# One head of a product-key memory layer moved from gathered rows to the dense form over all key pairs

## What was changed

Heads 5, 6 and 7 are dense and heads 0 to 4 gathered. A sequence has 48 dense groups for its 32 steps, so that steps work on one group and on two in turn (`groups_at`); the second one comes at the end of a step. VectorE does the first group of a step before the attention's pieces, not after them. The turned scores and codes of all three dense heads go into the free half of the PSUM bank of the gathered sums, and the waits that kept the front layers off their earlier place are gone. The units are ordered anew. The constant `RUN` equals `SEQS`.

```diff
-GATHERED = 6
+GATHERED = 5
...
-UNITS = [HEAD_B, 0, 1, 2, 3, HEAD_A, 4, 5]
-SUMS_AT = {0: 0, 1: 1, 2: 2, 3: 3, 4: 4, 6: 5}
-DIAGONALS_AT = {0: 1, 1: 2, 2: 3, 3: 4, 5: 5, 7: 0}
+UNITS = [D_THIRD, 0, 1, D_FIRST, 2, 3, D_SECOND, 4]
+SUMS_AT = {0: 0, 1: 1, 3: 2, 4: 3, 6: 4}
+DIAGONALS_AT = {0: 1, 1: 2, 3: 3, 4: 4, 7: 0}
...
+UNIT_GROUPS = DENSE * GROUPS
+def groups_at(step):
+    return range(step * UNIT_GROUPS // FRONT_STEPS, (step + 1) * UNIT_GROUPS // FRONT_STEPS)
...
-        code_ps = {HEAD_B: front_b, HEAD_A: front_a}
+        code_ps = kv_ps[:, 256:512]
...
@@ ScalarE, a step
                         back(i, u, step)
-                        dense(i, u * STEPS + step)
+                        dense_first(i, u * STEPS + step)
                         select(i + 1, u, step)
                         unit_diagonals(i, u, step)
                         front(i + 2, u * STEPS + step)
+                        dense_second(i, u * STEPS + step)
...
@@ TensorE, the front layers and codes
-                    if not isinstance(s, int) or s > 0:
-                        pe.wait_ge(codeT_ready, (s - 1) * DENSE + 1)
-                        hold(pe, s)
                     pe.wait_ge(pT_ready, s + 1)
...
-                    if not isinstance(s, int) or s > 0:
-                        pe.wait_ge(codeT_ready, s * DENSE)
-                        hold(pe, s)
                     transpose_norm(s, 4, xn[:, :])
...
+                    count = code_count(s, h)
+                    pe.wait_ge(score_code_ready, count)
+                    hold(pe, s)
+                    if not isinstance(count, int) or count > 1:
+                        pe.wait_ge(codeT_ready, count - 1)
+                        hold(pe, s)
+                    nc.tensor.transpose(code_ps[:, 0:TOK], key_score[:, :, :].rearrange("p a k -> p (a k)"), ident)
...
@@ TensorE, a step
                         step_start(i, u, step)
-                        dense_pairs(i, u * STEPS + step)
+                        dense_first(i, u * STEPS + step)
                         step_end(i, u, step)
                         front(i + 2, u * STEPS + step)
+                        dense_second(i, u * STEPS + step)
...
+            def dense_second(s, step):
+                for q in groups_at(step)[1:]:
+                    if not_last(s) or q < UNIT_GROUPS - GROUPS:
+                        dense_pairs(s, q)
+                    if not_last(s) or q <= UNIT_GROUPS - GROUPS:
+                        dense_sum_before(s, q)
```

More of the change, by code:

```diff
@@ L37 @@
 SEQS, TOK, DIM = 128, 128, 64
+RUN = SEQS
 GRAMS = (2, 3, 4)
@@ L63 @@
 NOT_RANKED = 64
-HEAD_A, HEAD_B = GATHERED, GATHERED + 1
-UNITS = [HEAD_B, 0, 1, 2, 3, HEAD_A, 4, 5]
-SUMS_AT = {0: 0, 1: 1, 2: 2, 3: 3, 4: 4, 6: 5}
-DIAGONALS_AT = {0: 1, 1: 2, 2: 3, 3: 4, 5: 5, 7: 0}
+D_FIRST, D_SECOND, D_THIRD = GATHERED, GATHERED + 1, GATHERED + 2
+UNITS = [D_THIRD, 0, 1, D_FIRST, 2, 3, D_SECOND, 4]
+SUMS_AT = {0: 0, 1: 1, 3: 2, 4: 3, 6: 4}
+DIAGONALS_AT = {0: 1, 1: 2, 3: 3, 4: 4, 7: 0}
+DENSE_AT = [u for u, h in enumerate(UNITS) if h >= GATHERED]
+UNIT_GROUPS = DENSE * GROUPS
+def groups_at(step):
+    return range(step * UNIT_GROUPS // FRONT_STEPS, (step + 1) * UNIT_GROUPS // FRONT_STEPS)
 C_ID, C_CAUSAL, C_BLOCK, C_IOTA, C_GRAM, C_PART, C_EPS = 0, 128, 256, 320, 320 + PAIRS, 323 + PAIRS, 324 + PAIRS
@@ L305, in tower @@
         pair_ps_ready, pair_exp_ready, pair_weight_ready = sem("pair_ps_ready"), sem("pair_exp_ready"), sem("pair_weight_ready")
-        dense_done, dense_set = [sem("dense_done_a"), sem("dense_done_b")], sem("dense_set")
+        dense_done, dense_set = [sem(f"dense_done{d}") for d in range(DENSE)], sem("dense_set")
         tables_loaded, y_ps_ready = sem("tables_loaded"), sem("y_ps_ready")
@@ L353, in store @@
                 sp.dma_start(out[bass.ds(s, 1), :, :].rearrange("a t d -> t (a d)"), out_sb[:, :]).then_inc(out_stored, 16)
-            with sp.Fori(0, SEQS) as s:
+            with sp.Fori(0, RUN) as s:
                 store(s)
-            sp.wait_ge(out_stored, 16 * SEQS)
+            sp.wait_ge(out_stored, 16 * RUN)
             sp.wait_ge(experts_stored, 16)
@@ L390, in _ @@
             token_rows(2)
-            with pool.Fori(0, SEQS - 2) as i:
+            with pool.Fori(0, RUN - 2) as i:
                 for h in range(GATHERED):
@@ L398, in _, with dense_head, group_count, not_last @@
             for h in range(GATHERED):
[L399 to L415, removed]
+                pool.wait_ge(kv_done, (RUN - 2) * GATHERED + h + 1)
+                head_rows(RUN - 1, h)
+            pool.wait_ge(emb_loaded, 48 * (RUN + 1))
+            pool.wait_ge(expert_arrived, 16 * (RUN + 1))
+        def dense_head(s, q):
+            return (q // GROUPS, s, q % GROUPS) if q < (DENSE - 1) * GROUPS else (DENSE - 1, s + 1, q % GROUPS)
+        def group_count(s, q):
+            return s * UNIT_GROUPS + q + GROUPS + 1
+        def not_last(s):
+            return not isinstance(s, int) or s < RUN - 1
+        def code_count(s, h):
+            return s * DENSE + [UNITS[u] for u in DENSE_AT].index(h) + 1
         class Kv:
@@ L555, in codes @@
                 if h >= GATHERED:
-                    act.wait_ge(code_ps_ready, s * DENSE + (h == HEAD_A) + 1)
+                    act.wait_ge(code_ps_ready, code_count(s, h))
                     hold(act, s)
-                    copy(scoreT[:, h - GATHERED, :], code_ps[h][:, 0:TOK])
-                    copy(codeT[:, h - GATHERED, :], code_ps[h][:, TOK:2 * TOK]).then_inc(codeT_ready, 1)
+                    copy(scoreT[:, h - GATHERED, :], code_ps[:, 0:TOK])
+                    copy(codeT[:, h - GATHERED, :], code_ps[:, TOK:2 * TOK]).then_inc(codeT_ready, 1)
             def dense(s, t):
@@ L565, in dense, with dense_first @@
                 nc.scalar.activation(pair_exp[:, t % 2, :], pair_ps[t % 2][:, 0:GROUP_COLS], ACT.Exp).then_inc(pair_exp_ready, 1)
+            def dense_first(s, step):
+                q = groups_at(step)[0]
+                if not_last(s) or q < UNIT_GROUPS - GROUPS:
+                    dense(s, q)
+            def dense_second(s, step):
+                for q in groups_at(step)[1:]:
+                    if not_last(s) or q < UNIT_GROUPS - GROUPS:
+                        dense(s, q)
             def diagonals(s, h, step, steps=STEPS):
@@ L606, in unit_diagonals @@
                     elif not last_seq:
-                        act.wait_ge(kv_done, s * GATHERED + GATHERED - 1)
+                        act.wait_ge(kv_done, s * GATHERED + GATHERED)
                         hold(act, s)
@@ L622, in _ @@
             diagonals(0, 0, 0, steps=1)
-            for t in range(GROUPS, 2 * GROUPS):
+            for t in range(UNIT_GROUPS - GROUPS, UNIT_GROUPS):
                 dense(-1, t)
-            with act.Fori(0, SEQS - 2) as i:
+            with act.Fori(0, RUN - 2) as i:
                 for u in range(HEADS):
@@ L637, in _ @@
                     if u > 0 and step == 0:
[L638 to L642, removed]
+                        codes(RUN - 1, u)
+                    back(RUN - 2, u, step)
+                    dense_first(RUN - 2, u * STEPS + step)
+                    select(RUN - 1, u, step)
+                    unit_diagonals(RUN - 2, u, step)
+                    dense_second(RUN - 2, u * STEPS + step)
             for u in range(HEADS):
                 for step in range(STEPS):
[L645 to L648, removed]
+                    back(RUN - 1, u, step)
+                    dense_first(RUN - 1, u * STEPS + step)
+                    unit_diagonals(RUN - 1, u, step, last_seq=True)
+                    dense_second(RUN - 1, u * STEPS + step)
         @block.vector
@@ L1011, in _ @@
             body(0)
-            with dve.Fori(1, SEQS - 2) as i:
+            with dve.Fori(1, RUN - 2) as i:
                 body(i)
@@ L1015, in _ @@
                 for step in range(STEPS):
[L1016 to L1019, removed]
+                    select(RUN - 1, u, step)
+                    dense_first(RUN - 2, u * STEPS + step)
+                    backs(RUN - 2, u, step)
+                    dense_second(RUN - 2, u * STEPS + step)
+            out_free(RUN - 2)
             carry()
@@ L1022, in _ @@
                 for step in range(STEPS):
[L1023 to L1027, removed]
+                    dense_first(RUN - 1, u * STEPS + step)
+                    backs(RUN - 1, u, step)
+                    dense_second(RUN - 1, u * STEPS + step)
+            out_free(RUN - 1)
+            back_end(RUN - 1)
         @block.tensor
@@ L1151, in codes @@
                 if h >= GATHERED:
-                    pe.wait_ge(score_code_ready, s * DENSE + (h == HEAD_A) + 1)
+                    count = code_count(s, h)
+                    pe.wait_ge(score_code_ready, count)
                     hold(pe, s)
-                    nc.tensor.transpose(code_ps[h][:, 0:TOK], key_score[:, :, :].rearrange("p a k -> p (a k)"), ident)
```

(70 more changed lines are left out.)

## The computation

```python
def _pk(x, Wq_pk, pk_keys):
    ...
    sim = jnp.einsum('pbnhd,pkhd->pbnhk', q, pk_keys)
    scores, idx = jax.lax.top_k(sim, 16)
    idx0 = idx[0]
    idx1 = idx[1] * 64
    index = (idx0[..., :, None] + idx1[..., None, :]).reshape(b, n, 8, 256)
    score = (scores[0][..., :, None] + scores[1][..., None, :]).reshape(b, n, 8, 256)
    final_scores, pk_idx = jax.lax.top_k(score, 16)
    final_indices = jnp.take_along_axis(index, pk_idx, axis=-1)
    return (jax.nn.softmax(final_scores, axis=-1), final_indices)
...
k = jnp.einsum('bnhk,bnhkd->bnhd', kv_scores, keys_table[ind])
v = jnp.einsum('bnhk,bnhkd->bnhd', kv_scores, values_table[ind])
sim = jnp.einsum('bihd,bjhd->bhij', q, k)          # causal softmax attention over k, v
...
return out @ Wo
```

## The kernel as it stood

| | of the span |
|---|---|
| span of the profiled execution, and its time | 16,550.9 us; the runs took 16,548.1 to 16,552.38 us |
| PE (TensorE matmul) busy | 13,256.8 us, 80% |
| DVE (VectorE) busy | 12,016.8 us, 73% |
| POOL (GpSimd) busy | 12,483.6 us, 75% |
| ACT (ScalarE) busy | 8,651.5 us, 52% |
| chain that ended last | POOL 70%, issue 24%, PE 3%, DVE 2% |
| granted TensorE clock | 0.81 to 0.82 in three stretches of 124 us from 8,000 us |
| DVE, gathered head: each of three passes over 16 x 50 pairs | 0.99 us |
| DVE, dense head: each of two key_hot passes | 1.22 us |
| DVE, 6,000 to 8,000 us: waits for b_probs of ACT, for pair_exp of ACT | 85.5 us, 31.0 us |

### One profiled run, no edit

The page is one execution under the profiler, slowest core; times in us unless marked ns, Lnnn a source line. Parts: engine busy times, 40 slices in busy tenths (PEclk is TensorE's granted clock), DMA queues, the critical chain, the costliest instruction groups (busy, mean ns, idle before and its releaser), DMA issues.

```text
span 16550.9 us, 366769 instructions
## 1 busy us (share of the span) xinstructions
PE 13256.8 (80%) x86403; PEld 11400.2 (69%) x86403; DVE 12016.8 (73%) x57270; ACT 8651.5 (52%) x31873; POOL 12483.6 (75%) x12808
## 2 busy tenths in 40 slices
PE   4888888788877878888877878888878887787787
PEld 4776767677766766677766766766667676666676
DVE  5777777777777777777777777777777777777776
ACT  3555555555555555555555555555555555555554
POOL 4777777777777777777777777777777777777777
PEclk8887887888788888788888887888888888888888
DMA  2222222222222222222222222222222222222222
GB/s 63 52 52 52 52 52 52 52 52 52 52 52 52 52 52 52 52 52 52 52 52 52 52 52 52 52 52 52 52 52 52 52 52 52 52 52 52 52 52 51
DMA packets 439122, 866.30 MB, mean 52 GB/s; under 512 B 224984, under 2 KB 227900, under 8 KB 437196
## 3 DMA queue, kind: packets, MB, share of 16 engines
q0 software_dynamic: 411792, 835.85, 19.8%
q1 hardware_dynamic: 25660, 16.59, 0.4%
HBM read 845.17 MB, written 6.44 MB: 51 GB/s over the span
## 4 chain that ended last, share of the span: by engine, by line
POOL 70%; issue 24%; PE 3%; DVE 2%; POOLq 1%; DVEq 1%; DMA 0%; SPq 0%; ACT 0%; ACTq 0%
POOL rows L364 67%; POOL emb L364 2%; PE kv_ps L1199 1%; POOL expert_w L364 1%; PE pair_ps L1165 1%; PE dense_ps L1178 0%; DMA expert_w<-expert_table,index_cur 0%; DVE pair_weight L741 0%; POOLq L313 0%; PE turn_ps L1227 0%; PE turn_ps L1226 0%; POOLq L380 0%; DVE rest L760 0%; PE turn_ps L1243 0%; PE turn_ps L1239 0%
## 5 line engine op out<-in xcount | busy, mean ns | idle before, releaser
L364 POOL DMA_INDIRECT rows<-in_kv_table,row_index x12288 | 11994.8, 976 | 3819.2 <-issue 3738.2
L576 ACT ACTIVATE diag<-C,weight 128x128 f32<-128x128 f32 x12288 | 3889.8, 390 | 0.0
L565 ACT ACTIVATE pair_exp<-pair_ps 128x256 f32<-128x256 f32 x4096 | 1568.2, 383 | 3778.7 <-PE pair_ps L1168 3730.1
L1199 PE MATMUL kv_ps<-diag,rows 128*128 128x128 f32 x24576 | 3318.9, 294 | 26.5 <-DMA rows<-in_kv_table,row_index 26.5
L1178 PE MATMUL dense_ps<-pair_weight,table 128*128 128x128 f32 x16384 | 3173.1, 325 | 200.5 <-DVE pair_weight L741 188.6
L1199 PEld LDWEIGHTS kv_ps<-diag,rows 128*128 128x128 f32 x24576 | 3222.6, 212 | 27.1 <-issue 27.1
L1165 PE MATMUL pair_ps<-scoreT,sel_sb 128*128 128x128 f32 x16384 | 3220.8, 327 | 0.0
L1165 PEld LDWEIGHTS pair_ps<-scoreT,sel_sb 128*128 128x128 f32 x16384 | 2572.1, 223 | 346.9 <-issue 217.0
L1178 PEld LDWEIGHTS dense_ps<-pair_weight,table 128*128 128x128 f32 x16384 | 2614.4, 227 | 273.3 <-issue 251.8
L1239 PE MATMUL turn_ps<-b_probsT,v_rows 128*64 128x128 f32 x2048 | 496.9, 330 | 2064.8 <-DVE b_probsT L878 2064.7
L741 DVE SCALAR_TENSOR_TENSOR pair_weight<-pair_ps,pair_exp 128x256 f32<-128x256 f32 x4096 | 1728.2, 422 | 339.3 <-ACT pair_exp L565 279.2
(11 more groups left out here) (209 smaller groups left out, 20544.4 us busy)
## 6 DMA issues: line engine op xcount, KB each, us to landing
rows<-in_kv_table,row_index POOLq DMA_INDIRECT x12288
emb<-in_emb,index_cur POOLq DMA_INDIRECT x387, 2.4
out<-out_sb SPq DMA_DIRECT2D x128, 32.0 KB
expert_table<-rows SPq DMA_DIRECT2D x1, 2193.0 KB, 9.6
expert_w<-expert_table,index_cur POOLq DMA_INDIRECT x129
rows<-in_wr SPq DMA_DIRECT2D x1, 2048.0 KB, 8.2
sel_sb<-in_sel SPq DMA_DIRECT2D x1, 2048.0 KB, 12.7
key_no_f<-in_key_no SPq DMA_DIRECT2D x1, 512.0 KB, 8.2
```

Source lines behind the costliest of these rows:

```text
L364: return nc.gpsimd.indirect_dma_start(out=dst, out_offset=None, in_=table, in_offset=bass.IndirectOffsetOnAxis(ap=index, axis=0))
L565: nc.scalar.activation(pair_exp[:, t % 2, :], pair_ps[t % 2][:, 0:GROUP_COLS], ACT.Exp).then_inc(pair_exp_ready, 1)
L576: last = nc.scalar.activation(diag[:, h % 2, k, :], ident, ACT.Copy, scale=weight[:, h, k:k + 1])
L1199: last = mm(kv_ps[:, 128 * (h % 2):128 * (h % 2) + TOK], rows[:, h, k, :], diag[:, h % 2, k, :], start=(k == 0), stop=(k == TOP - 1))
```

## Measured

The edit cost 11.4% of the run time.

The changed kernel takes 18,431.86 us (median of four runs, 18,370.84 to 18,491.52) against 16,548.93 us: 1.114 times as long, 95% interval 1.111 to 1.116. It was forecast to be faster.

The account below looks back on a forecast made before the run. The pace was to pass from the gathers (floor 13.9 ms) to VectorE (115 to 129 us a sequence) and TensorE (120 us at clock 0.8), alternately ahead: about 121 us a sequence, given as 15,750 us, range 15,000 to 16,600 us.

Parts of the forecast that it names:

- The gathers no longer set the pace, and the floor they leave is 13.9 ms: Row gathers: 16 fewer a sequence leave 84 at 1.287 us, 108 us; the engines taking over the dense head set the pace.
- VectorE gains 9.4 us of work a sequence, TensorE 16.6 us at the old clock: Busy time a sequence: VectorE from 93.9 to 103 us, TensorE from 103.6 to 120 us at granted clock 0.8.
- as was thought possible: TensorE's granted clock: might rise from 0.8 as the long waits for late tokens go, shortening its passes; no size given.
- The 9.8 us a sequence for late token rows go: VectorE's idle time: of 35.4 us a sequence, the 9.8 us waiting for token rows should go.
- 13.6 us a sequence of VectorE's waits on TensorE and ScalarE may shrink: VectorE's idle time: 13.6 us of waits on PE and ACT may shrink, so VectorE needs 115 to 129 us a sequence.
- The other side: VectorE keeps its waits, TensorE stays at the old clock, 16,900 us: Chain through VectorE (129 us) and TensorE (132 us at clock 0.8): 132 us a sequence, 16,900 us; slower given 0.18.
- About 121 us a sequence, so 15,750 us: Whole kernel: VectorE and TensorE alternately ahead in the lockstep of pairs, exponentials, weights and sums, about 121 us a sequence.
- the forecast gain of 800 us: Whole kernel: 15,750 us forecast against 16,548.93 us before; faster given 0.77.
- about as forecast: VectorE's busy time a sequence with three dense heads: forecast at 103 us.

## Afterwards

### Why the prediction was wrong

The kernel was forecast at 15,750 us and took 18,432. Main cause: the second dense group of a step stands at the end of TensorE's and ScalarE's step, and VectorE needs it in the same step. Before the change a group's pair matmuls stood at the start of a step and VectorE took them at its end. VectorE's wait for exponentials grew from 279 to 3,209 us. With the second group's pair matmuls and exponential moved ahead of the row sums, diagonals and front layers, and nothing else changed, the kernel took 17,157 us instead of 18,432, which is 1,275 of the 1,883 us lost. With ScalarE's half of that move alone it took 18,138 us, so most of the 1,275 us needs TensorE's earlier pair matmuls.

- *The gathers no longer set the pace, and the floor they leave is 13.9 ms.* Right: the share of GpSimd in the chain that ended last fell from 70% to 0, and the wait for token rows from 1,239 to 71 us. (84 gathers of 1.287 us for 128 sequences are 13.8 ms.)
- *VectorE gains 9.4 us of work a sequence, TensorE 16.6 us at the old clock.* Nearly right, TensorE's in part by luck: VectorE's busy time rose by 1,057 us, 8.3 a sequence, and TensorE's by 1,947, 15.2 a sequence. The 1.28 us of a dense group were read in a stretch (8,100 to 8,109 us) where the granted clock was 1.00, the level of 2.4 GHz, and not 0.8. Over the whole trace before, at a mean of 0.82, a group took 1.42 us of TensorE and a half sum 2.05 us, each matmul counted up to the start of the next; by these, 16 groups less two half sums are an estimated 18.7 us a sequence at the old clock. The clock rose to 0.87, as was thought possible, and made up for it.
- *The 9.8 us a sequence for late token rows go.* Only in part: 9.1 us went, but VectorE then stood 3.1 us at the same instruction at each turn of its loop, with no other engine named in the view. Before, this gap shows only 5 times at that instruction and the wait for token rows 123 times, so it presumably lay inside that wait. In the best reordered kernel (the second group early, and VectorE's first group behind the attention's pieces as before the change), writing out the loops of VectorE and TensorE five sequences to a turn took the time from 17,070 to 16,683 us. With TensorE's loop alone written out, in the kernel as changed, it stayed at 18,426.
- *13.6 us a sequence of VectorE's waits on TensorE and ScalarE may shrink.* This is the step that failed. The waits that were there did shrink (the softmax exponentials from 674 to 2 us), but the wait for the dense groups' exponentials, 2.2 us a sequence before, became 25.1 us, more than all that the term had allowed. The prediction priced the second groups by their durations and left out where they stand. A group passes TensorE, ScalarE, VectorE and TensorE again; in a step with two groups the way from the second pair matmuls to VectorE's weight has to fit between the end of TensorE's step and the end of VectorE's.
- *The other side: VectorE keeps its waits, TensorE stays at the old clock, 16,900 us.* Right in kind, too small: it took the old waits as the worst case. The time came out 1,532 us above even this.
- *About 121 us a sequence, so 15,750 us.* 121 us for 128 sequences are 15,488 us; no term accounts for the other 262.

The strongest rival was that 16 more groups just fill TensorE. The same groups placed in other steps took 17,570 us, 862 less; and with one matmul pass in six taken out of the best reordered kernel the time fell by only 337 us, though TensorE's busy time fell by 1,209 us (its granted clock fell from 0.92 to 0.83). So the loss is mainly not the amount of TensorE work. The change also moved the turned codes to another PSUM bank; this is no large rival, for TensorE waited 12 us for them in the whole span and ScalarE 295 us, against 202 before. It also ordered the units anew, which was not varied.

The account of the 1,883 us, by kernels that each add one move: the early second group 1,275; the attention's pieces ahead of the first group 87 on top (296 alone); the loops of TensorE and VectorE written out 388. The 134 us that are left, 0.8% over the kernel before, were not traced to a cause. Nor did the forecast gain of 800 us appear: with all of this mended, three dense heads still do not beat two. In that kernel a sequence takes 130.3 us of the span. VectorE is busy for 101.9 us of it, about as forecast, and waits 13.4 us on TensorE and ScalarE, where the kernel before had 13.2: these waits did not shrink even there, and what sets them is open. In the whole span VectorE still waits 1,195 us for exponentials and TensorE 1,297 us for weights; what a deeper pipeline than two pair banks would bring was not tried.

### What to carry to other kernels

When work leaves the engine that sets the pace, price what takes it over by its order as well as its durations: write down, for each hand-over between engines, in which step it is issued and in which step it is needed. Look first at a group whose producer stands last in a step and whose consumer stands in the same step: here such groups cost 1,275 us, 0.6 us for each of the 2,048. Also look under the wait that is about to go: another gap at the same instruction may lie beneath it.

### What the runs showed of the hardware

TensorE's loop was not reloaded before: the instruction queue q8 carried 22 packets in the whole span. (Its packets followed TensorE's program: 966 with only TensorE's loop written out, no change with only VectorE's or only ScalarE's order changed.) After the change it carried 1,142 packets, 18.71 MB, about 9 packets of 16 KB a turn, with an idle gap of 3.3 us at each turn (409.7 us in 124 times). With most of the third head's matmuls left out, both the packets and the gap were gone again:

```profile
q8 instruction: 23, 0.38, 0.0%
```

VectorE's loop had such a gap in every kernel with three dense heads and one sequence to a turn, 386 to 423 us over the span; with its loop written out five times 94.5 us were left. The Trainium skill (Runtime: NRT & Kernel Launch, Instruction fetch mechanics) says that a taken branch to a place that is not loaded must fetch it before the engine goes on; this case's trace agrees for TensorE: the gap of 3.3 us came at each turn, with the packets, and with the loop written out five times 966 packets stayed while the gaps fell from 409.7 to 83.2 us. For VectorE it shows a gap of 3.1 us that goes with the turns of the loop.
